# Small-head attention: one exponential instruction per head, read from PSUM with shift and sum on ScalarE, scores two pairs ahead, loop written out

**Profile.** How to read it: one execution, slowest core, us unless ns; L and a number is a source line. 1 busy time by engine, 2 the same in 40 slices (tenths; PEclk the granted TensorE clock), 3 DMA queues, 4 the chain that set the end, 5 groups by cost and what they waited for, 6 DMA issues and landing times. The chain is left out here.

```text
span 1243.2 us, 22158 instructions
## 1 busy us (share of the span) xinstructions
PE 1134.9 (91%) x7203; PEld 876.6 (71%) x7203; DVE 819.1 (66%) x1978; ACT 561.7 (45%) x967; POOL 580.1 (47%) x451
## 2 busy tenths in 40 slices
PE   6999999999999888998886999899999878979998
PEld 4667777777777456555554899778899754748897
DVE  5467777777776477799984677677888734940212
ACT  3587677677676123243341333353444322414331
POOL 5467667667666142356554122285566404311110
PEclk9899999999999898999997999899999979969999
DMA  6153312312210000132230111443444100010110
GB/s 130 40 146 82 66 40 51 68 40 51 68 40 1 0 1 0 41 80 60 59 80 18 32 40 41 103 85 92 110 121 115 27 1 0 1 51 17 52 34 17
DMA packets 115841, 65.38 MB, mean 53 GB/s; under 512 B 91356, under 2 KB 110920, under 8 KB 115784
## 3 DMA queue, kind: packets, MB, share of 16 engines
q1 hardware_dynamic: 115784, 64.62, 21.8%
HBM read 63.86 MB, written 0.52 MB: 52 GB/s over the span
## 5 line engine op out<-in xcount | busy, mean ns | idle before, releaser
L545 POOL TENSOR_TENSOR l_probs_low<-l_probs,l_probs_high 128x512 fp32r<-128x512 f32 x96 | 127.4, 1327 | 133.2 <-ACT l_probs L504 133.1
L2262 DVE SCALAR_TENSOR_TENSOR X<-ps,e_gate,X 128x128 f32<-128x128 f32 x328 | 88.6, 344 | 123.0 <-PE ps L2132 122.1
L503 ACT ACTIVATE l_probs_high<-ps 128x512 fp32r<-128x512 f32 (+1 forms) x208 | 124.7, 600 | 85.7 <-PE ps L398 84.3
L615 DVE TENSOR_REDUCE l_mx<-ps 128x1 fp32r<-128x1602 f32 x64 | 116.8, 1826 | 66.0 <-PE ps L375 66.0
L643 DVE TENSOR_TENSOR l_probs_low<-l_probs,l_probs_high 128x512 fp32r<-128x512 f32 (+1 forms) x112 | 118.1, 1060 | 27.9 <-ACT l_probs L504 27.7
L2186 ACT ACTIVATE e_hid<-ps,e_b 128x1024 f32<-128x1024 f32 x68 | 75.9, 1116 | 124.6 <-PE ps L2122 124.6
L2132 PEld LDWEIGHTS ps<-e_w,e_hid 128*128 128x128 f32 x1088 | 126.4, 193 | 5.9 <-issue 2.2
L2132 PE MATMUL ps<-e_w,e_hid 128*128 128x128 f32 x1088 | 128.2, 277 | 1.8 <-issue 1.8
L504 ACT ACTIVATE l_probs<-ps 128x512 f32<-128x512 f32 (+1 forms) x208 | 123.9, 596 | 0.0
L1607 POOL TENSOR_TENSOR l_krec<-l_n,nhalf 128x26 f32<-128x26 f32 x16 | 71.6, 4477 | 65.1 <-DVE l_n L1901 65.0
L2054 POOL CAST e_w_high<-e_w 128x128 fp32r<-128x128 f32 (+1 forms) x41 | 15.3, 374 | 164.2 <-DMA e_b<-in_b 146.6
(11 more groups left out here) (352 smaller groups left out, 2523.8 us busy)
## 6 DMA issues: line engine op xcount, KB each, us to landing
l_ctxT<-in_ctxT SPq DMA_DIRECT2D x32, 600.4 KB, 4.9
ctx_nat<-in_ctx SPq DMA_DIRECT2D x16, 576.0 KB
wide_context<-in_ctx SPq DMA_DIRECT2D x16, 576.0 KB
l_ctx<-in_ctx SPq DMA_DIRECT2D x16, 576.0 KB
e_w<-in_w SPq DMA_DIRECT2D x18, 256.0 KB, 3.0
e_w<-in_w SPq DMA_DIRECT2D x64, 64.0 KB, 1.8
X<-in_x SPq DMA_DIRECT2D x1, 512.0 KB, 4.2
wqC<-in_wqC SPq DMA_DIRECT2D x1, 512.0 KB
```

What stands on the lines that cost most here:

```text
L503: nc.scalar.activation(ph[0:r, s, :], score, ACT.Exp).then_inc(probs_high, 1)
L545: return nc.gpsimd.tensor_tensor(out, x, high, ALU.subtract)
L615: nc.vector.tensor_reduce(mx[:, b, r:r + 1], ps[:, MAXB:MAXB + 4, :].rearrange("p c n -> p (c n)")[:, 0:CTX + 1], axis=AX.X, op=ALU.max).t ...
L2262: V.scalar_tensor_tensor(out=m.X[:, tile, :], in0=ps[:, 4 + 2 * (i % 2) + tile // 4, (tile % 4) * P:(tile % 4 + 1) * P], scalar=gate[:, i ...
```

**Old kernel.**

| what | value |
|---|---|
| median of 3 runs | 1244.88 us (1240.61 to 1245.55) |
| the profiled execution's own time | 1245.56 us |
| its span | 1243.2 us |
| PE busy | 1134.9 us (91%) |
| DVE busy | 819.1 us (66%) |
| ACT busy | 561.7 us (45%) |
| POOL busy | 580.1 us (47%) |
| ACT exponentials of the two stages (L821, a_exps, 128x512) | 32, mean 630 ns |
| DVE maxima / subtractions / sums / reciprocals of them (L813, L815, L827, L830) | 32 each, mean 684 / 692 / 660 / 203 ns |

**Computes.**

```
x = x + _L0_attn_ref(_layernorm(x, axis=-1), ...)    # 16 heads of 8, causal
...
x = x + _L1_attn_ref(_layernorm(x, axis=-1), ...)    # 16 heads of 8, causal without every fourth key
# the core of both, per batch and head:
scores = jnp.einsum('bhqd,bhkd->bhqk', q, k) * SCALE
scores = jnp.where(attend, scores, -jnp.inf)
attn = jax.nn.softmax(scores, axis=-1)
out = jnp.einsum('bhqk,bhkd->bhqd', attn, v)
return out.transpose(0, 2, 1, 3).reshape(b, s, D_MODEL) @ W_o.T
```

**Modification.** The two stages get a softmax of their own (another stage keeps the old one). VectorE takes the maxima from PSUM and scales them to a shift of 8 numbers a row; the subtraction over 512 columns and the sums on VectorE are gone. ScalarE takes 8 exponentials a batch, each of 64 columns straight from PSUM, with the shift as bias and the sum accumulated by the instruction. The scores of pair t go to banks 0 and 1 for even t, 4 and 5 for odd t, and the exponentials have two buffers. TensorE's order becomes: turn the exponentials of t, scores of t+2, turn the output of t-1, values of t, output product of t-1. ScalarE's becomes: copy the turned exponentials of t, copy the turned output of t-1, exponentials of t+1. Loops with registers become straight code.

```diff
+class HeadSoftmax:
...
+    def maxima(self, dve, t, b, bank):
+        V, j, par = self.nc.vector, 2 * t + b, t % 2
+        self.scores_ready.wait(dve, j + 1)
+        V.tensor_reduce(self.mx[:, par, b, :], self.m.ps[:, bank, :].rearrange("p (h k) -> p h k", k=S), axis=AX.X,
+                        op=ALU.max).then_inc(self.mx_ready.sem, 1)
+        self.mx_ready.wait(dve, j + 1)
+        if t >= 2:
+            self.exps_ready.wait(dve, j - 3)
+        V.tensor_scalar(self.shift[:, par, b, :], self.mx[:, par, b, :], -self.scale, None, ALU.mult
+                        ).then_inc(self.shift_ready.sem, 1)
+
+    def exp(self, act, t, b, bank):
+        j, par = 2 * t + b, t % 2
+        self.shift_ready.wait(act, j + 1)
+        if t >= 2:
+            self.recip_ready.wait(act, j - 3)
+        for h in range(HP):
+            ins = self.nc.scalar.activation(self.exps[:, t % self.depth, h, b, :],
+                                            self.m.ps[:, bank, h * S:(h + 1) * S], ACT.Exp, scale=self.scale,
+                                            bias=self.shift[:, par, b, h:h + 1],
+                                            accum_out=self.sums[:, par, b, h:h + 1])
+        ins.then_inc(self.exps_ready.sem, 1)
+
+    def reciprocals(self, dve, t, b):
+        self.exps_ready.wait(dve, 2 * t + b + 1)
+        self.nc.vector.reciprocal(self.recip[:, t % 2, b, :], self.sums[:, t % 2, b, :]
+                                  ).then_inc(self.recip_ready.sem, 1)
...
+        def bank(t, b):
+            return 4 * (t % 2) + b
...
+                def scores(t):
+                    for b in range(2):
+                        operands_ready.wait(pe, 4 * t + 2 * b + 2)
+                        if t >= 2:
+                            sm.exps_ready.wait(pe, 2 * t + b - 3)
...
+                scores(0)
+                scores(1)
+                for t in range(PAIRS):
+                    turn_probs(t)
+                    if t + 2 < PAIRS:
+                        scores(t + 2)
+                    if t >= 1:
+                        turn_output(t - 1)
+                    values(t)
+                    if t >= 1:
+                        output(t - 1)
+                turn_output(PAIRS - 1)
+                output(PAIRS - 1)
...
+                def exp(t):
+                    if t >= 2:
+                        sm.turned.wait(act, 2 * (t - 1))
+                    for b in range(2):
+                        sm.exp(act, t, b, bank(t, b))
...
+                exp(0)
+                for t in range(PAIRS):
+                    copy_probs(t)
+                    if t >= 1:
+                        copy_output(t - 1)
+                    if t + 1 < PAIRS:
+                        exp(t + 1)
+                copy_output(PAIRS - 1)
...
+                maxima(0)
+                maxima(1)
+                reciprocals(0)
+                for t in range(PAIRS):
+                    if t >= 1:
+                        divide(t - 1)
+                    if t >= 2:
+                        update(t - 2)
+                    if t + 2 < PAIRS:
+                        maxima(t + 2)
+                    if t + 1 < PAIRS:
+                        reciprocals(t + 1)
+                divide(PAIRS - 1)
+                update(PAIRS - 2)
+                update(PAIRS - 1)
```

More of the change, by code:

```diff
@@ L846, in copy_turned, with __init__, close, turn @@
                                 ).then_inc(self.probsT_ready.sem, 1)
+class HeadSoftmax:
+    def __init__(self, nc, m, name, sb, scale, depth):
+        self.nc, self.m, self.scale, self.depth = nc, m, scale, depth
+        self.exps, self.probsT = sb("exps", [P, depth, HP, 2, S]), sb("probsT", [P, HP, P])
+        self.mx, self.shift, self.sums, self.recip = (sb(n, [P, 2, 2, HP]) for n in ("mx", "shift", "sums", "recip"))
+        self.signals = {n: m.tally("softmax_" + n) for n in (
+            "scores_ready", "mx_ready", "shift_ready", "exps_ready", "recip_ready", "probs_ready", "turned",
+            "probsT_ready")}
+        (self.scores_ready, self.mx_ready, self.shift_ready, self.exps_ready, self.recip_ready, self.probs_ready,
+         self.turned, self.probsT_ready) = self.signals.values()
+    def close(self, divided=True):
+        for tally in self.signals.values():
+            if divided or tally is not self.probs_ready:
+                tally.close(BATCHES)
+    def maxima(self, dve, t, b, bank):
[23 more added lines that the diff above has]
+                                  ).then_inc(self.recip_ready.sem, 1)
+    def turn(self, pe, probs, bank):
+        for hp in range(HP):
+            ins = self.nc.tensor.transpose(self.m.ps[:, bank + hp // 4, (hp % 4) * P:(hp % 4 + 1) * P],
+                                           probs[:, hp].rearrange("p b k -> p (b k)"), self.m.ident[:])
+            if hp % 4 == 3:
+                ins.then_inc(self.turned.sem, 1)
+    def copy_turned(self, act, t, bank):
+        for c in range(2):
+            self.turned.wait(act, 2 * t + c + 1)
+            self.nc.scalar.copy(self.probsT[:, 4 * c:4 * c + 4, :],
+                                self.m.ps[:, bank + c, :].rearrange("p (h i) -> p h i", i=P)
+                                ).then_inc(self.probsT_ready.sem, 1)
@@ L862, in small_heads_stage @@
         sb = m.scoped(ctx, name)
-        sm = Softmax(nc, m, name, sb, float(8) ** -0.5)
+        sm = HeadSoftmax(nc, m, name, sb, float(8) ** -0.5, 2)
         q2, kb = sb("q2", [P, 2, 2, S]), sb("kb", [P, 2, HP, S])
         o, oT = sb("o", [P, HP, 2, 8]), sb("oT", [P, P])
+        def bank(t, b):
+            return 4 * (t % 2) + b
         with nc.Block() as block:
[L867 to L908, removed]
@@ L910, in _ @@
             @block.tensor
             def _(pe):
[L912 to L948, removed]
+                def scores(t):
[3 more added lines that the diff above has]
+                            sm.exps_ready.wait(pe, 2 * t + b - 3)
+                        out = ps[:, bank(t, b), :]
+                        nc.tensor.matmul(out, m.ident_bf[:], mask_bf[:], start=True, stop=False)
+                        nc.tensor.matmul(out, q2[:, b].rearrange("p h i -> p (h i)"),
+                                         kb[:, b].rearrange("p h k -> p (h k)"), start=False, stop=True
+                                         ).then_inc(sm.scores_ready.sem, 1)
@@ new lines, in turn_probs, with turn_output @@
+                def turn_probs(t):
+                    sm.exps_ready.wait(pe, 2 * t + 2)
+                    if t >= 1:
+                        sm.probsT_ready.wait(pe, 2 * t)
+                    sm.turn(pe, sm.exps[:, t % 2], 2)
+                def turn_output(t):
+                    o_copied.wait(pe, 4 * t + 4)
+                    if t >= 1:
+                        x_updated.wait(pe, t)
+                    nc.tensor.transpose(ps[:, 7, 0:P], o[:].rearrange("p a b d -> p (a b d)"), m.ident[:]
+                                        ).then_inc(o_turned.sem, 1)
@@ new lines, in values @@
+                def values(t):
+                    if t >= 1:
+                        o_copied.wait(pe, 4 * t)
+                    for hp in range(HP):
+                        if hp % 4 == 0:
+                            sm.probsT_ready.wait(pe, 2 * t + hp // 4 + 1)
+                        ins = nc.tensor.matmul(ps[:, 6, 32 * hp:32 * hp + 32], sm.probsT[:, hp, :],
+                                               m.V[:, t, hp].rearrange("p b c -> p (b c)"), start=True, stop=True)
+                    ins.then_inc(pv_ready.sem, 1)
@@ new lines, in output @@
+                def output(t):
+                    oT_copied.wait(pe, t + 1)
+                    nc.tensor.matmul(ps[:, 7, P:2 * P], oT[:], wo[:], start=True, stop=bo is None
+                                     ).then_inc(y_ready.sem, 1)
+                    if bo is not None:
+                        nc.tensor.matmul(ps[:, 7, P:2 * P], m.ones[0:1, 0:P], bo[:], start=False, stop=True
+                                         ).then_inc(y_ready.sem, 1)
+                scores(0)
+                scores(1)
@@ L950, in _ @@
+                for t in range(PAIRS):
[5 more added lines that the diff above has]
+                    values(t)
+                    if t >= 1:
+                        output(t - 1)
+                turn_output(PAIRS - 1)
+                output(PAIRS - 1)
             @block.scalar
             def _(act):
-                act_exp(act, 0, True)
-                act_copy_probs(act, 0, True)
@@ new lines, in copy_probs, with copy_output @@
+                def copy_probs(t):
+                    if t >= 1:
+                        pv_ready.wait(act, t)
+                    sm.copy_turned(act, t, 2)
+                def copy_output(t):
+                    o_turned.wait(act, t + 1)
+                    nc.scalar.copy(oT[:], ps[:, 7, 0:P]).then_inc(oT_copied.sem, 1)
+                exp(0)
+                for t in range(PAIRS):
+                    copy_probs(t)
```

(43 more changed lines are left out.)

**Effect.** New time over old: 1.0418, so slower.

The changed kernel takes 1296.53 us (median of 4 runs, 1288.42 to 1300.73) against 1244.14 us before (median of 4): 1.0418 times as long, 95% interval 1.0362 to 1.0473. That is 52 us slower. The profiled execution took 1300.73 us, the longest of the four, with a span of 1298.7 us.

The account below looks back on a forecast made before the run. It took TensorE and VectorE to bound the stages before, and a serial chain after: 3.9 + 4.9 = 8.8 us a pair, some 10.5 with mixed clocks, 4.8 us more on 14 periods, 67 us; 1312 us, range 1278 to 1350.

Parts of the forecast that it names:

- TensorE and VectorE held the stage together: Second stage before the change: in six microseconds PE is busy for 6.00, DVE for 5.38, ACT for 2.74.
- relieving VectorE could bring nothing: Both stages: VectorE no longer limits, TensorE keeps all its work, so a pair can hardly fall below today's 5.67 us.
- The 5.3 us of TensorE work: Each pair: TensorE has 5.3 us of work, so it idles over 2 us in a pair of 8.8 us.
- ScalarE waits for scores it does not need: Between a pair's exponentials and the next: transposes, two batches of scores, output turn and copy take some 3.9 us.
- TensorE's idle time brings the clock down: Each pair: TensorE idles over 2 us; similar idling at the stage's end had cut the clock to 0.82, then 0.50.
- The chain of 8.8 us at full clock: Each pair, run serially: 3.9 us between the exponentials plus 4.9 us of exponentials gives 8.8 us.
- the mixture of clocks: Each pair: between 8.8 us at full clock and about 12.4 at half, some 10.5 us with a little for sums.
- The exponentials' 4.9 us a pair: ScalarE, each pair: 16 activations of 64 columns at 304 ns take 4.9 us, before any cost of the accumulated sum.
- The 67 us in all: Whole kernel: 4.8 us more on each of 14 periods of the two stages, 67 us slower.
- 14 alike periods of +4.8 us: The two stages: each of their 14 periods lengthens by the same 4.8 us.

**Why the prediction was right, and which of its terms were off.**

**The main cause.** The change made the two stages slower by 52 us (1296.5 against 1244.1 us) because 16 short exponentials with their sums occupy ScalarE for 4.85 us a pair, where two long ones took about 1.3 us, in an order in which they overlap with little else, and because TensorE, idle meanwhile, runs at its lower clock for part of what follows. With the old arithmetic put back and all the rest of the change kept (order, banks, straight code), the kernel took 1243.9 us, the time of before. A pair of batches, the unit of the loop, went from 5.67 to 10.14 us: 4.85 us of exponentials plus 5.29 us from the last of them to the first of the next pair. Of the 4.5 us more, two runs price 1.7 us as the lower clock (10.14 to 8.44 us with TensorE kept busy by unused products), 1.5 us as scores in ScalarE's way (8.44 to 6.94 us with the turn of the output ahead of them, the clock at 1.00 in both), and 1.3 us (6.94 less 5.67) is left, mostly ScalarE's own exponentials.

**That TensorE and VectorE held the stage together, so that relieving VectorE could bring nothing.** Right for TensorE, which was busy for 5.67 of 5.67 us before. VectorE had 0.62 us a pair to spare (5.05 of 5.67), so it was near the limit and not at it. No run relieved VectorE alone, so that this could bring nothing is argued from these shares. The 5.3 us of TensorE work that the prediction used stands in none of its rows; TensorE's busy time was 5.67 us before, and 5.96 us at full clock with the turn of the output moved.

**That ScalarE waits for scores it does not need.** Right: moving them out of its way gave back half of the loss. ScalarE's queue puts the copy of the turned output ahead of the next exponentials, and TensorE's queue put two batches of scores ahead of that turn. With the turn moved ahead of the scores, and nothing else, the kernel took 1269.6 us, and a full pair 6.94 us, with ScalarE busy for 6.09: what then remains is mostly ScalarE's own work. Part of the 27 us gained is the clock, which was back at 1.00 there.

**That TensorE's idle time brings the clock down.** Right. TensorE idled for 2.68 us a pair, and the granted clock was 0.83 on average, a mixture of its two levels, 1.2 and 2.4 GHz; the clock fell just after TensorE had begun its work again, and the first score product took 1.91 us where the second took 1.02. With ten products, their result unused, filling the gap the clock was 1.00, the pair 8.44 us and the kernel 1272.3 us. The Trainium skill (TensorE: Matmul & The Clock Gate, "What's actually happening") calls the lower level the default that activity lifts. That run agrees: adding useless work made the kernel 24 us faster.

**The chain of 8.8 us at full clock, and the mixture of clocks.** The prediction added 3.9 us between the exponentials and 4.9 us for them; with TensorE kept busy at full clock a pair took 8.44 us, 0.4 us less. For half clock it doubled 3.6 us of TensorE to come to 12.4 us, but its own terms are 1.04 and 2.3 us, 3.3 together, since 0.27 us of the 3.6 is ScalarE's copy. The 10.5 us between the two ends was chosen and not worked out, so that the measured 10.14 us lies close to it is in part luck.

**The exponentials' 4.9 us a pair.** Right in sum (4.85 us) by luck, off in both its terms. It took 16 times 304 ns for activations that don't overlap, and left the sums open but for "a little". Without the sums the activations overlap and take 3.38 us for 16, some 0.21 us each, and the reads of the accumulated sums, 256 instructions of their own of 254 ns, stretch that to 0.30 us. The Trainium skill (ScalarE: Activation LUTs, "What ACT_TABLE_LOAD costs") gives 280 ns + 0.833 ns a column with a per-partition bias and an overlap of 93 ns back to back, an estimate of 0.24 us for 64 columns. The measured 0.21 us lies somewhat below it.

**The 67 us in all.** Here two terms were mis-sized, and they partly made up for each other. It counted 14 alike periods of +4.8 us. A full period was +4.5 us (10.14 less 5.67), and in the trace only four intervals between output copies per stage are full; the last three take 7.1, 7.6 and 5.3 us in the second stage, as no scores are left to make, and for the last no exponentials either. From the first output copy to the last the second stage takes 60.5 us (1093.24 to 1153.77) where it took 42.4, and the first 60.3 where it took 40.9: 37.5 us together. Another 15 us lie ahead of the first output copy, which the prediction left out: from the first exponential to it, 8.7 and 9.2 us before and 16.5 us in both stages after, as the exponentials of two pairs and the wait between them lie there. About 6 of the 15 us come with the new order alone: with the old arithmetic in it that stretch took 11.9 us in both stages, and the rest of the stages gave most of it back. Together the parts make 52.6 us, where the two profiled executions' spans differ by 55.5 us and the medians by 52. That a sum of 14 equal periods came within 15 us of this is in part luck: only 8 of the 14 were full, and the stretch it left out made up for some of the others.

**The costs don't add.** Moving the turn saves 27 us, filling the gap 24 us, and leaving out the sums 33 us, 84 us together of a loss of 52. Each also shortens or fills the same idle time of TensorE, and the clock stood at 1.00 in the full pairs of the second stage in all three, so each takes the clock's share with it. No run had two of them at once.

**What to carry to other kernels.**

Before work is moved from one engine to another, ask which engine is busy for the whole period: TensorE was here, and the one relieved, VectorE, was not. The one loaded, ScalarE, got eight short instructions a batch of some 0.21 us each where one of 0.63 us had done, plus another for each accumulated sum. In queues that run in order, look for the operation that the next long piece waits for, and put it ahead of work that nobody waits for yet: one swap of two calls gave back half of this loss. Here a new idle time of TensorE cost twice, once itself and once as a lower clock behind it, 1.7 us of each full pair.

**What was not expected of the hardware.**

The scaling of the maxima to a shift, 8 columns on VectorE, took 0.73 to 0.75 us where GpSimd was laying out operands and 0.17 us where it was not. The timeline of the changed kernel:

```profile
1112.73 1.04 POOL L1024 TENSOR_TENSOR a_kb<-kT,kmask 128x512 f32<-128x512 f32 x1
...
1113.06 0.74 DVE L877 TENSOR_SCALAR a_shift<-a_mx 128x8 f32<-128x8 f32 x1
...
1133.24 0.17 DVE L877 TENSOR_SCALAR a_shift<-a_mx 128x8 f32<-128x8 f32 x1
```

The first ends at 1113.80 us, just behind GpSimd's product at 1113.77 us; the maxima, of 512 columns from PSUM, took 0.69 us at either time. The trace has 32 scalings: 28 start during such a product of GpSimd and end 0.02 to 0.04 us behind it, and the 4 that run without one take 0.17 us. The scaling seems to wait until GpSimd's instruction is done, and not to be slowed in proportion. The Trainium skill (GPSIMD Engine Reference, "Specifications") says that the two engines share their interfaces to SBUF, with contention where a VectorE instruction works in a mode with two ports or reads two inputs from SBUF. The scaling has one input there, and no row shows its mode; no run tested this by itself. In the pair shown it costs nothing, since ScalarE was not waiting for the shift. At the start of each stage ScalarE was, and the first scaling held it some 0.6 us longer.

A second one: within each full pair the recorded length of the small exponentials grows from 0.32 to 0.41 us, and that of the reads from 0.20 to 0.30 us, while they keep starting every 0.29 us. Here the length of such a row overstates what one instruction costs, and the distance of starts tells it.
